# First feed forward: the bias as a nine-row product, the activation reads PSUM, a DMA turns the activations

### Which function is being tuned?

```python
def act_quant(x):
    scale = 127.0 / jnp.clip(jnp.max(jnp.abs(x), axis=-1, keepdims=True), 1e-05)
    q = jnp.clip(jnp.round(x * scale), -128.0, 127.0) / scale
    return x + jax.lax.stop_gradient(q - x)

def bitlinear(x, w, b):
    xq = act_quant(rmsnorm(x))
    wq = weight_quant(w)
    return jnp.einsum('bsd,fd->bsf', xq, wq) + b
h = bitlinear(x, w1, b1)          # 512 -> 2048
h = jax.nn.gelu(h, approximate=False)
return bitlinear(h, w2, b2)       # 2048 -> 512
...
x = x + _L0_ffn_ref(_layernorm(x, axis=-1), L0_ffn_w1, L0_ffn_b1, L0_ffn_w2, L0_ffn_b2)
x = x + _L1_attn_ref(_layernorm(x, axis=-1), ...)
```

### Which lines change?

The first bias is no longer added by VectorE. It is split into three bf16 parts, laid by nine DMAs as nine rows of `b1`; the inverse of each row's scale is split into three parts too (`rparts`), spread to nine columns (`rp`), turned by TensorE into `rT`, and a product over nine rows adds bias/scale to the banks, which the activation then reads with its scale. The turn of the rounded tile goes from TensorE and ScalarE to a DMA. The first eight tiles' second bias moves from GpSimd to VectorE; the weight split is done in the first eight tiles, two blocks per tile; the late tiles' roots come first in GpSimd's list; lags grow, that of the second product from 4 to 6.

```diff
@@ -911,41 +911,68 @@
 
     with ExitStack() as ctx:
         ph = Phase(nc, ctx, "f0")
-        b1 = ph.sb("b1", [P, F])
+        b1 = ph.sb("b1", [9, F], BF16)
+        b1_cols = ph.sb("b1_cols", [P, F // P])
+        b1_parts = ph.sb("b1_parts", [P, 3, F // P], BF16)
         b2 = ph.sb("b2", [P, D])
         w_unit = ffn.unit
         ps = ph.banks()
         b_in = ph.sem("b_in")
-        b1_in = [ph.sem(f"b1_in{n}") for n in range(4)]
+        b1_in = ph.sem("b1_in")
+        b1_placed = [ph.sem(f"b1_placed{i}") for i in range(3)]
+        qhT_in = [ph.sem(f"qhT_in{p}") for p in range(2)]
...
+        rp = ph.sb("rp", [P, TB, 9], BF16)
+        rparts = ph.sb("rparts", [P, TB, 3], BF16)
+        rinv = ph.sb("rinv", [P, TB])
...
         psT = ps[:, 0, 0:D // 2].bitcast(BF16)
+        psR = ps[0:9, 5].bitcast(BF16)
         psH = lambda n: ps[:, 1 + n]
-        psU = [ps[:, 5 + n].bitcast(BF16) for n in range(2)]
...
+        def turned(eng, t):
+
+            if t >= 0:
+                eng.wait_ge(qhT_in[t % 2], t // 2 * 16 + 16)
+
+        def spread(t, n=1):
+
+            return (rp[:, t:t + n].rearrange("p t (g c) -> p t g c", g=3),
+                    rparts[:, t:t + n, :].unsqueeze(2).to_broadcast([P, n, 3, 3]))
+
+        def place_b1(eng, i):
+
+            for g in range(3):
+                eng.wait_ge(b1_own, 2 * g + 1 if g < 2 else 4)
+                row = 3 * g + i
+                eng.dma_start(b1[row:row + 1].rearrange("a (p n) -> a p n", p=P), b1_parts[:, g]).then_inc(b1_placed[i], 16)
 
...
         @block.sync
         def _(sp):
-            for n in range(4):
-                cols = slice(n * D, (n + 1) * D)
-                sp.dma_start(b1[:, cols], d["b_f0_1"][:, cols]).then_inc(b1_in[n], 16)
+            sp.dma_start(b1_cols[:], d["b_f0_1"][0:1, :].rearrange("a (p n) -> (a p) n", p=P)).then_inc(b1_in, 16)
             sp.dma_start(b2[:], d["b_f0_2"]).then_inc(b_in, 16)
+            place_b1(sp, 0)
             for n, name in enumerate("qkvo"):
                 sp.dma_start(inf.raw[:, n], d[f"w_a1{name}"]).then_inc(attn_in[n], 16)
             sp.dma_start(inf.beta[:], d["beta"]).then_inc(inf.loaded, 16)
             sp.dma_start(inf.mine[:], d["mine"]).then_inc(inf.loaded, 16)
 
+            for t in range(TB):
+                reached(sp, qh_ready, t)
+                freed(sp, y_psum, t)
+                sp.dma_start_transpose(qhT[:, t % 2], qh[:, t % 2]).then_inc(qhT_in[t % 2], 16)
+
         @block.gpsimd
         def _(pool):
             nc.gpsimd.memset(inv_f[:], 1.0 / F).then_inc(made, 1)
             pool.wait_ge(made, 1)
+            place_b1(pool, 2)
             tt = nc.gpsimd.tensor_tensor
...
             def add_b2(t, p):
 
-                if t == 0:
+                if t < EARLY:
+                    return
+                if t == EARLY:
                     pool.wait_ge(b_in, 16)
-                if t >= EARLY:
-                    reached(pool, xn_ready, t - EARLY)
+                reached(pool, xn_ready, t - EARLY)
                 tt(x[:, t], x[:, t], b2[:], ALU.add).then_inc(b2_added, 1)
+
+            def part_scale(t, p):
+
+                s = t + EARLY
+                reached(pool, r_made, t)
+                nc.gpsimd.tensor_copy(rparts[:, s, 0:1], rinv[:, s:s + 1]).then_inc(r_parted, 1)
+                reached(pool, r_parted, t, 1, 4)
+                tt(rinv[:, s:s + 1], rinv[:, s:s + 1], rparts[:, s, 0:1], ALU.subtract).then_inc(r_parted, 1)
+                reached(pool, r_parted, t, 2, 4)
+                nc.gpsimd.tensor_copy(rparts[:, s, 1:2], rinv[:, s:s + 1]).then_inc(r_parted, 1)
+                reached(pool, r_parted, t, 3, 4)
+                tt(rparts[:, s, 2:3], rinv[:, s:s + 1], rparts[:, s, 1:2], ALU.subtract).then_inc(r_parted, 1)
+                reached(pool, r_parted, t, 4, 4)
+                out, parts = spread(s)
+                nc.gpsimd.tensor_copy(out, parts).then_inc(r_late, 1)
 
             def h_root(t, p):
 
@@ -994,18 +1042,22 @@
 
             def round_h(t, p):
 
-                freed(pool, qhT_psum, t, 2, 2)
+                turned(pool, t - 2)
                 reached(pool, h_rounded, t)
                 carry_wait(nc, pool, consts)
                 nc.gpsimd.tensor_scalar(qh[:, p], hid[:, p], -ROUND, 1.0, ALU.add, ALU.mult).then_inc(qh_ready, 1)
...
             def split_weights(t, p):
 
-                n, c = divmod(t, DC)
-                pool.wait_ge(attn_in[n], 16)
-                nc.gpsimd.tensor_copy(inf.wh[:, n, c], inf.raw[:, n, c]).then_inc(wh_made, 1)
-                pool.wait_ge(wh_made, t + 1)
-                nc.gpsimd.tensor_tensor(inf.wl[:, n, c], inf.raw[:, n, c], inf.wh[:, n, c], ALU.subtract).then_inc(wl_made, 1)
+                if t >= EARLY:
+                    return
+                for m in (2 * t, 2 * t + 1):
+                    n, c = divmod(m, DC)
+                    pool.wait_ge(attn_in[n], 16)
+                    nc.gpsimd.tensor_copy(inf.wh[:, n, c], inf.raw[:, n, c]).then_inc(wh_made, 1)
+                    pool.wait_ge(wh_made, m + 1)
+                    nc.gpsimd.tensor_tensor(inf.wl[:, n, c], inf.raw[:, n, c], inf.wh[:, n, c],
+                                            ALU.subtract).then_inc(wl_made, 1)
 
...
-            run_stages(pool, [(3, round_h), (0, late(x_roots)), (2, h_root), (2, add_b2), (2, split_weights), (2, clear)])
+            run_stages(pool, [(0, late(x_roots)), (1, late(part_scale)), (3, add_b2), (4, round_h), (3, h_root),
+                              (3, split_weights), (3, clear)])
 
         @block.vector
         def _(dve):
@@ -1071,24 +1124,63 @@
                 reached(dve, ax_own, t, 1, 2)
                 nc.vector.reciprocal(ax[:, p, 2:3], ax[:, p, 1:2]).then_inc(ax_own, 1)
 
-                nc.vector.tensor_scalar(ffn.scale[:, t + EARLY:t + EARLY + 1], ax[:, p, 1:2], w_unit[:, 0:1], None, ALU.mult)
+                nc.vector.tensor_scalar(ffn.scale[:, t + EARLY:t + EARLY + 1], ax[:, p, 1:2], w_unit[:, 0:1], None,
+                                        ALU.mult).then_inc(scale_made, 1)
                 reached(dve, ax_own, t, 2, 2)
                 freed(dve, rounded, t)
                 nc.vector.tensor_scalar(ax[:, p, 3:4], ax[:, p, 2:3], rs[:, p, 5:6], 127.0, ALU.mult,
                                         ALU.mult).then_inc(kx_ready, 1)
                 reached(dve, kx_ready, t)
                 nc.vector.tensor_scalar(xn[:, p], xn[:, p], ax[:, p, 3:4], ROUND, ALU.mult, ALU.add).then_inc(rounded, 1)
-
-            def bias(t, p):
-
-                freed(dve, qh_ready, t)
-                for n in range(4):
-                    if t == 0:
-                        dve.wait_ge(b1_in[n], 16)
-                    reached(dve, h_psum, t, n + 1, 4)
-                    cols = slice(n * D, (n + 1) * D)
-                    nc.vector.scalar_tensor_tensor(out=hid[:, p, cols], in0=psH(n), scalar=ffn.scale[:, t:t + 1],
-                                                   in1=b1[:, cols], op0=ALU.mult, op1=ALU.add).then_inc(h_biased, 1)
+                reached(dve, scale_made, t)
+                nc.vector.reciprocal(rinv[:, t + EARLY:t + EARLY + 1],
+                                     ffn.scale[:, t + EARLY:t + EARLY + 1]).then_inc(r_made, 1)
+
+            def early_scales():
+
+                early = slice(0, EARLY)
+                nc.vector.reciprocal(rinv[:, early], ffn.scale[:, early]).then_inc(r_own, 1)
+                dve.wait_ge(r_own, 1)
...
+                dve.wait_ge(r_own, 5)
+                out, parts = spread(0, EARLY)
+                nc.vector.tensor_copy(out, parts).then_inc(r_early, 1)
+
+            def split_b1():
+
+                dve.wait_ge(b1_in, 16)
+                nc.vector.tensor_copy(b1_parts[:, 0], b1_cols[:]).then_inc(b1_own, 1)
+                dve.wait_ge(b1_own, 1)
+                nc.vector.tensor_tensor(b1_cols[:], b1_cols[:], b1_parts[:, 0], ALU.subtract).then_inc(b1_own, 1)
+                dve.wait_ge(b1_own, 2)
+                nc.vector.tensor_copy(b1_parts[:, 1], b1_cols[:]).then_inc(b1_own, 1)
+                dve.wait_ge(b1_own, 3)
+                nc.vector.tensor_tensor(b1_parts[:, 2], b1_cols[:], b1_parts[:, 1], ALU.subtract).then_inc(b1_own, 1)
+
+            def keep_early_rT():
+
+                dve.wait_ge(r_psum, 1)
+                nc.vector.tensor_copy(rT[:, 0:EARLY].rearrange("r t n -> r (t n)"), psR).then_inc(rT_early, 1)
+
+            def keep_rT(t, p):
+
+                reached(dve, r_psum, t + 1)
+                nc.vector.tensor_copy(rT[:, t + EARLY], psR[:, 0:P]).then_inc(rT_late, 1)
+
+            def add_b2(t, p):
+
+                if t >= EARLY:
+                    return
+                if t == 0:
+                    dve.wait_ge(b_in, 16)
+                nc.vector.tensor_tensor(x[:, t], x[:, t], b2[:], ALU.add).then_inc(b2_early, 1)
 
             def top_h(t, p):
 
@@ -1112,8 +1204,7 @@
 
             def scale_h(t, p):
 
-                freed(dve, x_added, t)
```

(152 more changed lines are left out.)

### Where does the old version spend its time?

How to read it: one execution, slowest core, us unless ns; L and a number is a source line. 1 busy time by engine, 2 the same in 40 slices (tenths; PEclk the granted TensorE clock), 3 DMA queues, 4 the chain that set the end, 5 groups by cost and what they waited for, 6 DMA issues and landing times. The chain is left out here.

```text
span 1072.2 us, 25307 instructions; the slowest of 8 cores (1061.7 to 1072.2 us)
## 1 busy us (share of the span) xinstructions
PE 967.8 (90%) x9835; PEld 653.0 (61%) x9835; DVE 748.6 (70%) x1571; ACT 649.2 (61%) x1427; POOL 362.2 (34%) x634
## 2 busy tenths in 40 slices
PE   5999985999999859989869999999999987998996
PEld 2454444766766424444447778777778756587885
DVE  5435425799789546799836888888888885566553
ACT  4234372677777548888947656666656544327663
POOL 2433433333233126788730122232222134332000
PEclk9999996899999878999989999999999997999999
DMA  8500900000000060000020000010000002405550
GB/s 260 179 2 2 313 1 1 2 2 1 2 2 3 1 207 1 1 2 1 1 86 2 2 2 2 2 41 3 2 2 2 2 2 65 175 26 171 184 171 27
DMA packets 14607, 52.25 MB, mean 49 GB/s; under 512 B 2763, under 2 KB 3019, under 8 KB 11672
## 3 DMA queue, kind: packets, MB, share of 16 engines
q1 hardware_dynamic: 14488, 50.63, 14.6%
HBM read 49.58 MB, written 1.05 MB: 47 GB/s over the span
## 5 line engine op out<-in xcount | busy, mean ns | idle before, releaser
L739 ACT ACTIVATE x_probs<-x_banks,x_ntop 128x77 f32<-128x77 f32 x256 | 79.6, 337 | 32.1 <-DVE x_ntop L621 32.1
L1224 PE MATMUL f_banks<-store_store,f_qhT 128*128 128x512 bf16 x256 | 57.9, 379 | 2.3 <-DVE all_x L1126 1.5
L2406 DVE TENSOR_TENSOR store_store<-store_store 128x1024 bf16<-128x1024 f32 x30 | 37.2, 1241 | 27.8 <-ACT store_store L2484 27.7
L739 ACT ACTIVATION_READ_ACCUMULATOR x_probs<-x_banks,x_ntop 128x1 f32 x256 | 55.7, 218 | 0.0
L412 PE MATMUL a_banks<-a_wh,a_xh 128*128 128x512 bf16 x192 | 51.0, 388 | 3.6 <-DVE a_wl L273 1.6
L1214 PE MATMUL f_banks<-store_first,f_qxT 128*128 128x512 bf16 x128 | 41.6, 409 | 13.5 <-ACT f_qxT L1141 13.5
L1988 PE MATMUL a_banks<-a_xh,store_wh 128*128 128x128 bf16 x512 | 50.6, 222 | 3.2 <-ACT a_v L1813 1.8
L1090 DVE SCALAR_TENSOR_TENSOR f_hid<-f_banks,store_scale,f_b 128x512 f32<-128x512 f32 x64 | 45.2, 745 | 10.6 <-DMA f_b<-in_b_f 7.3
L2736 PE MATMUL l_banks<-all_x,store_store 128*128 128x256 bf16 x384 | 48.4, 277 | 4.2 <-DVE all_x L2462 3.2
L412 PE MATMUL a_banks<-a_wh,a_xl 128*128 128x512 bf16 x192 | 51.1, 390 | 0.0
L1988 PE MATMUL a_banks<-a_xl,store_wh 128*128 128x128 bf16 x512 | 50.4, 222 | 0.0
(11 more groups left out here) (421 smaller groups left out, 2853.1 us busy)
## 6 DMA issues: line engine op xcount, KB each, us to landing
store_store<-in_w_f SPq DMA_DIRECT2D x32, 512.0 KB, 3.6
store_store<-in_w_f SPq DMA_DIRECT2D x8, 1024.0 KB, 17.2
all_x<-in_x SPq DMA_DIRECT2D x16, 256.0 KB, 2.9
store_store<-in_w_x SPq DMA_DIRECT2D x4, 1024.0 KB, 9.2
store_store<-in_w_a SPq DMA_DIRECT2D x4, 512.0 KB, 10.5
f_b<-in_b_f SPq DMA_DIRECT2D x5, 256.0 KB, 6.5
store_store<-in_w_a SPq DMA_DIRECT2D x4, 256.0 KB, 5.7
store_store<-in_w_x0q SPq DMA_DIRECT2D x1, 1024.0 KB, 10.7
```

Source lines behind the costliest of these rows:

```text
L739: e = nc.scalar.activation(probs[:, p, h], psS(j)[:, n], ACT.Exp, bias=ntop[:, p, h:h + 1], accum_out=total[:, p, h:h + 1])
L1224: mm = nc.tensor.matmul(psY, qhT[:, p, c, :], ffn.down(c), start=c == 0, stop=c == FC - 1)
L2406: nc.vector.tensor_tensor(wl[:, r].rearrange("p w c t -> p (w c t)"), raw[:, r], wh[:, r].rearrange("p w c t -> p (w c t)"), ALU.subtract) ...
```

### What were the times without the change?

| | before |
|---|---|
| median of 3 runs | 1073.88 us (1072.41 to 1074.39) |
| profiled execution | 1073.94 us, span of its slowest core 1072.2 us |
| spans of the cores | 1061.7 to 1072.2 us, granted clock 0.955 to 0.967 |
| PE busy | 967.8 us (90%) |
| DVE, ACT, POOL busy | 748.6 us (70%), 649.2 us (61%), 362.2 us (34%) |

### Faster or slower?

Run time went up by 1.7%.

The changed kernel took 1090.6 us (1087.15 to 1095.24), the kernel before 1073.1 us in the same rounds: a ratio of 1.017 (95% interval 1.015 to 1.0191), 17.5 us slower. No engine's busy time grew much, and three shrank. TensorE 978.3 us (967.8 before), VectorE 714.8 (748.6), ScalarE 618.4 (649.2), GpSimd 363.5 (362.2).

What follows compares the result with a forecast made beforehand. TensorE was taken as the limit at 8.5 us a tile, 136 us for 16 tiles; with about 6, 4 and 14 us for the ends, the stage sums to 160 us against 169.4. Kernel: 1064 us, range 1053 to 1083.

Steps and rivals of the forecast that it cites:

- TensorE, 8.8 - 1.2 + 0.9 = 8.5 us, becomes the limit: 16 x 8.5 = 136 us: Per tile, TensorE's busy 8.8 us loses 1.2 of turns, gains 0.9 of nine-row products; 16 tiles take 136 us.
- Five GpSimd operations: Five small operations per late tile on GpSimd, estimated at 1.3 us.
- the weight split that left GpSimd there: In the late tiles GpSimd loses the weight split, 1.8 us.
- The nine-row products: Four nine-row products per tile on TensorE, 4 x 0.23 = 0.9 us at the second product's rate.
- what was taken away: Per tile: VectorE's bias 3.0 us, ScalarE's evictions of turned activations 1.9 us, TensorE's 16 turns 1.2 us.
- 14 us at the end of the phase: After the last first product, activation, square, root, scaling, rounding and transfer leave TensorE little work, about 14 us.
- The strongest way to the slow side: A DMA turn of 12 us: 10.5 us a tile, stage about 192 us, kernel 1096 us.
- About 2 us of waiting on TensorE: With one set of first-product banks, TensorE waits about 2 us for each of the first three activations, about 6 us.

### Why was the prediction wrong?

The forecast was 1064 us, faster by 9 to 10 us, with a range of 1053 to 1083. Measured were 1090.6 us, slower by 17.5 us than 1073.1.

**Main cause.** The changed kernel needs, for each of the eight late tiles, the inverse of its scale in three parts, turned to rows, and waits for the rows before the first product starts: five operations on GpSimd, a turn on TensorE, a copy on VectorE. Each stands in an in-order list between work of other tiles. With that whole path left out, the last eight intervals between activations fell from 90.0 to 76.3 us (78.1 in the kernel before), and the phase from 184.1 to 168.9 us (168.4 before). So the path costs 13.7 us in those intervals, which had grown by 11.9, and 15.2 us of the 15.7 by which the phase had grown. The kernel's ratio to the one before fell from 1.017 to 1.0058, about 12 us. With the five GpSimd operations put back and the turn and copy still out, the sum was 84.2 us and the ratio 1.0127: of the 13.7 us, 7.9 are GpSimd's operations, 5.8 the turn, the copy and the wait for it.

**The step that failed: "TensorE, 8.8 - 1.2 + 0.9 = 8.5 us, becomes the limit: 16 x 8.5 = 136 us".** The prediction had seen that no engine was full and that they waited for each other, and then set the pace by the fullest engine all the same. That held in the early tiles. In the late ones GpSimd went round a ring of 10.6 us: its list, the bound on VectorE that needs its last result, the next tile's statistics, and GpSimd's list again. TensorE's work did not set that pace, and behind the ring it waited for the turned rows. Five GpSimd operations had been estimated at 1.3 us; they take 1.2. They were set off against the weight split that left GpSimd there, which is a sum of busy time. But GpSimd waited 2.9 us at the top of its list for VectorE, which in turn waited for the list's last root: the 1.2 us came in full, and in five of the eight intervals they are just the difference between the runs with the parts and without. Nor had the weight split gone far. It moved to the first eight tiles, two blocks or 3.8 us per tile, and GpSimd makes the late tiles' roots three tiles ahead of it. So for the first late tiles splits and parts stood in one list, which took 10.75 us from roots to roots without a wait, and 9.5 us with the parts left out. The copy of the turned rows, behind the maximum of the tile before, was not in the forecast at all, nor was TensorE's wait for it, 12.8 us in the slowest core and 5.1 of them at the first late tile. Moving that copy ahead of the maximum, and nothing else, took the last eight intervals from 90.0 to 84.8 us and the kernel from a ratio of 1.017 to 1.0104, 7 us.

**The nine-row products were mis-sized.** Four of them were put at 0.9 us a tile. They take 5.14 - 3.46 = 1.7 us when each follows its four full products, and 4.51 - 3.46 = 1.05 us when all four stand together: about 0.2 us goes for each change from 128 to 9 rows and back, four a tile or one. The early interval was 8.8 us against 8.5 forecast and 8.9 before, so that the early tiles gained about 1 us in all. That 8.5 came so near is partly luck. The forecast started from 8.8 us of TensorE work a tile, the mean over the whole phase with its stretches at a lower clock. At full clock the trace of the kernel before has 3.46 us for the first product, 3.55 for the second, 0.23 and 1.06 for the turns, 8.3 in all, so an oversized start made up for most of the undersized products. With the products grouped it was 8.2 us. The Trainium skill, page "TensorEngine Tiling (Array Packing)", section Key Properties, says that changing the tiling mode, not just the tile, drains TensorE. The 0.2 us per change and back would fit that; whether a nine-row product counts as another mode, no run here shows.

**Of what was taken away, most had not been on the path.** TensorE's turns and ScalarE's copies of them out of the banks had not been on the path of the early tiles: with the DMA turn alone on the kernel before (and the second product one tile later) the intervals of tiles 4 to 6 stayed at 8.9 us. With the nine-row products left out of the changed kernel the second to the fifth interval fell to between 6.9 and 8.1 us. From the two together it follows, though no run shows it by itself, that VectorE's bias, 3 us, had been on that path, and that what TensorE got in its place filled it. The run with the DMA turn alone was even slower than the kernel before, by a ratio of 1.0137, because TensorE, with nothing to turn, idled before each first product and then ran it at half clock in many tiles (granted clock 0.83 to 0.91 in the late stretches). With the 16 turns kept as idle filler the clock was at 1.00 in three of four such stretches and the kernel at 1.0064. The Trainium skill, page "TensorE: Matmul & The Clock Gate", section What's actually happening, has it that "the default state is throttled, and activity releases the throttle"; the trace agrees, with pairs of products at 1.06 us after the idling and at 0.59 us later. In the changed kernel the same shows at the first late tile: 5.1 us of waiting, then a granted clock of 0.74 from 464 to 472 us, and a first product of 7.1 instead of 5.14 us.

**The ends.** The forecast added 14 us at the end of the phase in which TensorE has little to do. Behind the last first product stand four second products of 3.6 us, 14.4 of the 20.9 us from the last activation to the end, so TensorE stood still for only about 6.5: this term was more than twice too large, which hid part of what the tiles were underrated by. All the same the end is 4.2 us longer than before, 3.3 of them with the DMA turn alone, and the start is 1.3 us longer, with TensorE waiting 1.7 us for the rows laid by small DMAs. These ends alone take away the gain: with the late tiles' path left out, all fifteen intervals together are 3.9 us shorter than in the kernel before, and start and end 5.2 us longer.

**What was right.** The strongest way to the slow side was named as a slow transfer, and it didn't come: the DMA turn was estimated at 5 to 8 us and landed in 4.3. The kernel ended on the slow side by another way. About 2 us of waiting on TensorE were forecast at each of the first three activations, and it waited 2.15, 2.21 and 2.21.

**What stays open.** The parts do not add up to the microsecond: with the late rows left out the phase is as long as before in its trace, but the kernel is still 0.6% slower (0.25 to 0.91%). On the average over all cores it is 1.9 us longer, in the slowest core 6 us, and the trace is of one of its two shortest executions. Taking the nine-row products out, grouping them, or moving one stage each changed the end of the phase by up to 1.7 us, and none of the runs says why. With the turn put back on TensorE, ahead of the next first product, the kernel took 1146.5 us because of a new ring, so the nine-row bias without the DMA turn was never measured in an order that works. Nor was the wait for the turned rows moved behind the sixteen large products, or the parts of the scale given to another engine.

### What carries over to other kernels?

Where engines wait for each other in turn, as here, the pace is the longest ring through their in-order lists, not the fullest engine. Before a change adds an operation to a list, walk the ring that the list is on, from the operation's result back to its input one tile earlier, and add it there in full, however idle its engine is.
A small operand that a product needs last belongs as early in its engine's list as its source allows, and products of another row count belong together.
Work taken from TensorE is no gain where it filled a gap: the gap may lower the clock of the products behind it.
A longer lag between two stages is paid once, at the end: count the products that are left after the last first one.

### What did the runs show of the hardware that was not expected?

- A DMA turn of 128 x 2048 bf16 (512 KB) from SBUF to SBUF landed in 4.3 us, close to the 4.0 us of a plain 512 KB load in the same kernel. The Trainium skill, page "Advanced Engine Details and Errata", section X-Bar Transpose (TRN2), says that these are as fast as regular DMAs, and the trace agrees to 0.3 us at this size.
- A product over 9 rows takes as long as one over 128 rows, 0.22 us: four in a row add 1.05 us, which is 4 x 0.216 and about 0.2 us for the change of row count and back.
- With the turns done by DMA, dropping their 1.1 us per tile from TensorE lowered its granted clock, and adding them back as idle work made the kernel 0.7% faster (1.0137 to 1.0064).
- VectorE's normalisation of a late tile took 3.02 us while GpSimd cleared memory (from 479.52 us in the changed kernel), 1.42 us in the two tiles before it, while GpSimd split weights, and 0.54 us in the next tile. No run separated the two engines there.
